# Selecting 16 or 8 of 64 code columns of `up` by one-hot matmuls instead of GpSimd gathers

### What does this kernel compute?

```python
# block 2 (I = 1376, H = 512, CS = 8, CB = 8192)
Wg = codebook[idx_gate].reshape(I, H)     # idx_gate: (1376, 64)
Wu = codebook[idx_up].reshape(I, H)       # idx_up:   (1376, 64)
Wd = codebook[idx_down].reshape(H, I)     # idx_down: (512, 172)
h = silu(x @ Wg.T) * (x @ Wu.T)
out = h @ Wd.T
# whole: x = layernorm(x + attention(x)); x = layernorm(x + coded_ffn(x))
#        x = layernorm(x + linear_attention(x)); x = layernorm(x + int_ffn(x))
```

### What does the change do?

`up` loses its last 16 columns (tiles of parity 0) or 8 (parity 1) to the one-hot rounds, ahead of the 16 rounds of `down`: 20 or 18 rounds a tile. The result goes straight into the free end of the staged row (or of the gathered row, in the last tile). The candidates of a group lie as 8 x 16 instead of 16 x 8, laid out on the host in `book_rows`, so that the sum over 16 reads neighbours. Staging and loading of `up` move only the gathered columns, in a transfer of their own. The table of masks has 80 columns instead of 64.

```diff
+PICKED_UP = (16, 8)
+ROUND = SEQ // P
+def up_columns(par):
+    return D // CODE - PICKED_UP[par]
+def rounds_of(par):
+    return (D // CODE + PICKED_UP[par]) // ROUND
+def gathered_up_to(t, par):
+    pair = up_columns(0) + up_columns(1)
+    half = pair // 2
+    return t * half + (up_columns(0) if par == 0 else pair - half)
+def rounds_before(t, par):
+    pair = rounds_of(0) + rounds_of(1)
+    half = pair // 2
+    return t * half + (rounds_of(0) - half if par else 0)
...
-                        for c in range(N_CODES):
+                        for c in range(N_CODES if k == 0 else up_columns(par)):
...
-                NIDX = ROUND * ROUNDS
+                NIDX = max(PICKED_UP) + D // CODE
...
-                        e.dma_start(stage[par][:, 0:2, :], wdram[bass.ds(tiles2, 2), :, :].rearrange("k p c -> p k c")
+                        cols = up_columns(par) * CODE
+                        e.dma_start(stage[par][:, 0, :], wdram[bass.ds(tiles2 if isinstance(t, int) else e.snap(tiles2), 1), :, :].rearrange("k p c -> (k p) c")
+                                    ).then_inc(done, 16)
+                        e.dma_start(stage[par][:, 1, 0:cols],
+                                    wdram[bass.ds(tiles2 + 1 if isinstance(t, int) else e.snap(tiles2 + 1), 1), :, 0:cols].rearrange("k p c -> (k p) c")
...
+                    if k == 1:
+                        e.wait_ge(pick["reduced"], rounds_before(t, par) + PICKED_UP[par] // ROUND)
                     if k == 2:
-                        e.wait_ge(pick["reduced"], (t + 1) * ROUNDS)
+                        e.wait_ge(pick["reduced"], rounds_before(t, par) + rounds_of(par))
...
-                    for q in range(ROUNDS):
+                    for q in range(rounds):
                         pick_rows(q)
...
+                    def picked_rows(q):
+                        if q >= up_rounds:
+                            return down_rows[:, (q - up_rounds) * w:(q - up_rounds + 1) * w]
+                        first = up_columns(par) * CODE + q * w
+                        rows = gathered_rows[:, 1, :] if is_int(t, FT - 1) else stage[par][:, 1, :]
+                        return rows[:, first:first + w]
...
-                        e.tensor_tensor(masked_f[:, q % 2, :].rearrange("p (a b) -> p a b", b=CODE),
-                                        banks[G_BANK + q % 2][:].rearrange("p (a b) -> p a b", b=CODE),
-                                        entry_hot.rearrange("p a b -> p (a b)")[:, q * ROUND * LO:(q + 1) * ROUND * LO]
-                                        .unsqueeze(2).to_broadcast([P, ROUND * LO, CODE]), ALU.mult
+                        e.tensor_tensor(masked_f[:, q % 2, :].rearrange("p (g k l) -> p g k l", g=ROUND, k=CODE),
+                                        banks[G_BANK + q % 2][:].rearrange("p (g k l) -> p g k l", g=ROUND, k=CODE),
+                                        entry_hot[:, at + q * ROUND:at + (q + 1) * ROUND, :]
+                                        .unsqueeze(2).to_broadcast([P, ROUND, CODE, LO]), ALU.mult
                                         ).then_inc(pick["masked"], 1)
...
-                        e.tensor_reduce(down_rows[:, q * w:(q + 1) * w].rearrange("p (g k) -> p g k", g=ROUND),
-                                        masked_f[:, q % 2, :].rearrange("p (g l k) -> p g k l", g=ROUND, l=LO),
+                        e.tensor_reduce(picked_rows(q).rearrange("p (g k) -> p g k", g=ROUND),
+                                        masked_f[:, q % 2, :].rearrange("p (g k l) -> p g k l", g=ROUND, k=CODE),
                                         AX.X, ALU.add).then_inc(pick["reduced"], 1)
...
+    book_rows = a["L0_codebook"].reshape(-1, P, 16, CODE).transpose(1, 0, 3, 2).reshape(P, -1, 16 * CODE)
```

More of the change, by code:

```diff
@@ L132, in base, with build @@
         return g * self.per[kind] + (self.first[kind] - self.per[kind])
-def build(nc, x, w_q, w_k, w_v, w_o, codebook, idx, qkv_w, out_w, gate_w, norm_w, decay,
+def up_columns(par):
[10 more added lines that the diff above has]
+    return t * half + (rounds_of(0) - half if par else 0)
+def build(nc, x, w_q, w_k, w_v, w_o, codebook, book_rows, idx, picked_idx, qkv_w, out_w, gate_w, norm_w, decay,
           wf_gate, wf_up, wf_down, scales, out, wdram, phases="ABCD"):
@@ L759, in gather_gpsimd, with write, body @@
             def gather_gpsimd(e):
[L762 to L767, removed]
+                def write(k, t, par):
+                    cols = N_CODES if k == 0 else up_columns(par)
+                    e.wait_ge(gathered[k], 16 * ((t + 1) * N_CODES if k == 0 else gathered_up_to(t, par)))
+                    e.dma_start(wdram[bass.ts(t * 2 + k, 1), :, 0:cols * CODE].rearrange("a p c -> (a p) c"),
+                                gathered_rows[:, k, 0:cols * CODE]).then_inc(written[k], 16)
+                def body(t, par, first, last):
                     m = FLAST if last else P
@@ L789, in body @@
                                 if k and not last:
-                                    write(0, t)
+                                    write(0, t, par)
                                     load_idx(e, 0, t + 1, idx_loaded)
                                 elif not k and not first:
-                                    write(1, t - 1)
+                                    write(1, t - 1, 1 - par)
                                     load_idx(e, 1, t, idx_loaded)
[L795 to L798, removed]
+                body(0, 0, True, False)
+                with e.Fori(0, (FT - 3) // 2) as i:
+                    body(i * 2 + 1, 1, False, False)
+                    body(i * 2 + 2, 0, False, False)
+                body(FT - 2, 1, False, False)
+                body(FT - 1, 0, False, True)
             engines["gpsimd"].append(gather_gpsimd)
@@ L805, in mlp @@
             if coded:
-                cut_r, cut_f, (cut_b, cut_h), close = arenas(name, 10240, 9600, 6200)
+                cut_r, cut_f, (cut_b, cut_h), close = arenas(name, 10240, 9984, 6216)
             else:
@@ L816, in mlp @@
             if coded:
-                ROUND = SEQ // P
-                ROUNDS = KB * (P // CODE) // ROUND
-                NIDX = ROUND * ROUNDS
+                NIDX = max(PICKED_UP) + D // CODE
                 book = cut_f(HI_BLOCKS, LO * CODE)
@@ L866, in load @@
                     rows = t * P if isinstance(t, int) else e.snap(t * P)
-                    tiles2 = t * 2 if isinstance(t, int) else e.snap(t * 2)
+                    tiles2 = t * 2
                     now = t if isinstance(t, int) else e.snap(t)
@@ L875, in load @@
                         e.sem_inc(may_load, 1)
-                        e.dma_start(codes_d.bitcast(I32), idx[bass.ds(now, 1), 2, :, :].rearrange("a p c -> (a p) c")
+                        e.dma_start(codes_d.bitcast(I32), picked_idx[bass.ds(now, 1), :, :].rearrange("a p c -> (a p) c")
                                     ).then_inc(pick["codes_loaded"], 16)
@@ L903, in sync @@
                     arena_left(e)
-                    e.dma_start(book, codebook.rearrange("(b p l) k -> p b (l k)", p=P, l=LO)
-                                ).then_inc(pick["book_loaded"], 16)
+                    e.dma_start(book, book_rows).then_inc(pick["book_loaded"], 16)
                 tiles(e, load)
-            per_load = 16 if coded else 48
+            per_load = 32 if coded else 48
             def dest(k, par, lo):
@@ L934, in turn @@
                     if k < 2 and is_int(t, FT - 1):
-                        e.wait_ge(gathered[k], FT * 16 * N_CODES)
+                        e.wait_ge(gathered[k], 16 * (FT * N_CODES if k == 0 else gathered_up_to(t, par)))
                     elif k == 0:
@@ L952, in gather @@
                 def gather(t, par):
+                    rounds = rounds_of(par)
+                    before = rounds_before(t, par)
+                    at = max(PICKED_UP) - PICKED_UP[par]
                     def spread_rows(q):
-                        if late(t * ROUNDS + q, 2):
-                            e.wait_ge(pick["spread_copied"], t * ROUNDS + q - 1)
+                        if late(t * rounds + q, 2):
+                            e.wait_ge(pick["spread_copied"], before + q - 1)
                         for g in range(ROUND):
-                            c = q * ROUND + g
+                            c = at + q * ROUND + g
                             op = e.matmul(banks[U_BANK + q % 2][:, g * P:(g + 1) * P],
@@ L965, in pick_rows @@
                     def pick_rows(q):
-                        e.wait_ge(pick["hot"], t * ROUNDS + q + 1)
-                        if late(t * ROUNDS + q, 2):
-                            e.wait_ge(pick["masked"], t * ROUNDS + q - 1)
+                        e.wait_ge(pick["hot"], before + q + 1)
+                        if late(t * rounds + q, 2):
+                            e.wait_ge(pick["masked"], before + q - 1)
                         for g in range(ROUND):
@@ L988, in gather @@
```

(89 more changed lines are left out.)

### What did one profiled run look like?

The page is one execution under the profiler, slowest core; times in us unless marked ns, Lnnn a source line. Parts: engine busy times, 40 slices in busy tenths (PEclk is TensorE's granted clock), DMA queues, the critical chain, the costliest instruction groups (busy, mean ns, idle before and its releaser), DMA issues.

```text
span 3239.8 us, 57977 instructions
## 1 busy us (share of the span) xinstructions
PE 2900.2 (90%) x20804; PEld 2487.4 (77%) x20804; DVE 1930.6 (60%) x4124; ACT 1274.1 (39%) x2378; POOL 1683.9 (52%) x1706
## 2 busy tenths in 40 slices
PE   7999999999799999953537499999999999999898
PEld 6888888887789888852526388888888888888686
DVE  5666766665878888751516345555555555555656
ACT  3444544444221111210001265555555555555321
POOL 7777777777777777777777422222222222222000
PEclk9999999999899999986768699999999999999899
DMA  3111111110111110101010111111111111110111
GB/s 82 40 40 39 26 39 20 39 20 8 26 22 16 16 16 10 16 8 14 8 14 4 34 39 39 55 42 39 39 45 52 39 39 39 58 39 26 49 41 41
DMA packets 166371, 103.62 MB, mean 32 GB/s; under 512 B 57776, under 2 KB 142256, under 8 KB 166224
## 3 DMA queue, kind: packets, MB, share of 16 engines
q1 hardware_dynamic: 118928, 89.92, 9.2%
q0 software_dynamic: 47296, 11.63, 4.3%
HBM read 94.09 MB, written 7.34 MB: 31 GB/s over the span
## 4 chain that ended last, share of the span: by engine, by line
PE 42%; POOL 41%; issue 14%; DVE 1%; DMA 1%; ACT 0%; POOLq 0%; SPq 0%; DVEq 0%; ACTq 0%
POOL gathered_rows L784 41%; PE bank L391 14%; PE bank L392 14%; PE bank L393 14%; DMA gathered_rows<-in_codebook_dram,codes_at 1%; PE bank L1421 1%; POOL coded_weights_dram L764 0%; DVE acc L1154 0%; POOL codes_at L349 0%; DVE stats L232 0%; DVE x_lo L222 0%; DVE acc L245 0%; DMA plain_c<-in_gate_w_dram 0%; DVE acc L1685 0%; ACT x_hi L281 0%
## 5 line engine op out<-in xcount | busy, mean ns | idle before, releaser
L784 POOL DMA_INDIRECT gathered_rows<-in_codebook_dram,codes_at x1408 | 1359.3, 965 | 425.8 <-issue 421.7
L972 PE MATMUL bank<-bf_code 128*128 128x128 bf16 x8448 | 506.2, 220 | 12.9 <-DVE bf_code L1228 11.7
L1691 POOL TENSOR_TENSOR rounded_c<-plain_c,rounded_c 128x512 fp32r<-128x512 f32 x128 | 174.5, 1364 | 639.9 <-ACT rounded_c L1500 639.8
L972 PEld LDWEIGHTS bank<-bf_code 128*128 128x128 bf16 x8448 | 478.9, 98 | 35.1 <-DVE bf_code L1228 19.1
L391 PE MATMUL bank<-x_hi,rounded_c 128*128 128x512 f32 x1024 | 414.0, 404 | 5.9 <-DVE x_lo L222 3.0
L393 PE MATMUL bank<-x_hi,rounded_c 128*128 128x512 f32 x1024 | 405.2, 396 | 0.0
L392 PE MATMUL bank<-x_lo,rounded_c 128*128 128x512 f32 x1024 | 404.8, 395 | 0.0
L1597 DVE TENSOR_TENSOR plain_c<-plain_c,bank 128x512 f32<-128x512 f32 x256 | 174.7, 682 | 231.9 <-PE bank L393 231.9
L391 PE MATMUL bank<-rounded_a 128*128 128x512 f32 (+3 forms) x768 | 274.5, 357 | 10.6 <-DVE rounded_a L723 8.1
L1110 ACT ACTIVATE fp_code<-bank 128x512 f16<-128x512 f32 x176 | 105.0, 597 | 450.6 <-PE bank L961 446.0
L392 PE MATMUL bank<-rounded_a 128*128 128x512 f32 (+3 forms) x768 | 266.9, 347 | 0.0
(11 more groups left out here) (144 smaller groups left out, 5699.7 us busy)
## 6 DMA issues: line engine op xcount, KB each, us to landing
plain_c<-in_qkv_w_dram SPq DMA_DIRECT2D x96, 256.0 KB, 3.4
gathered_rows<-in_codebook_dram,codes_at POOLq DMA_INDIRECT x1408
plain_a<-in_w_q_dram SPq DMA_DIRECT2D x8, 1024.0 KB, 5.3
plain_a<-in_w_o_dram SPq DMA_DIRECT2D x8, 1024.0 KB
plain_c<-in_gate_w_dram SPq DMA_DIRECT2D x32, 256.0 KB, 2.8
plain_c<-in_out_w_dram SPq DMA_DIRECT2D x32, 256.0 KB, 2.7
plain_c<-in_decay_dram SPq DMA_DIRECT2D x32, 256.0 KB, 2.7
coded_weights_dram<-gathered_rows POOLq DMA_DIRECT2D x20, 256.0 KB, 2.4
```

What stands on the lines that cost most here:

```text
L784: e.indirect_dma_start(gathered_rows[0:m, k, c * CODE:(c + 1) * CODE], None, codebook, bass.IndirectOffsetOnAxis(ap=codes_at[0:m, k, c:c + ...
L972: op = e.matmul(banks[G_BANK + q % 2][:, g * P:(g + 1) * P], row_hot[:, q % 2, b, g * P:(g + 1) * P], part[:, b, :], start=(b == 0 and n = ...
L1691: e.tensor_tensor(c_lo[k], c_stage[k], c_hi[k].bitcast(F32), ALU.subtract).then_inc(c_ready[k], 1)
```

### How fast was the old version?

| | before |
|---|---|
| time, median of 3 runs | 3241.83 us (3240.92 to 3242.26) |
| span of the profiled execution, which is its own time here | 3239.8 us |
| PE / PEld busy | 2900.2 us (90%) / 2487.4 us (77%) |
| DVE / ACT / POOL busy | 1930.6 / 1274.1 / 1683.9 us |
| mean granted TensorE clock | 0.951 |
| chain that ended last | PE 42%, POOL 41%, issue 14% |

### What did the forecast say?

The prediction took gathers to bound the coded stage before the change and TensorE after it: -235 us of waits + 105 us of rounds = -130, with 10 us of restarts -140, giving 3102 us, range 3080 to 3128.

### Did it help?

The edit saved 5.0% of the run time.

The kernel with the change takes 3078.43 us (median of 4 runs, 3074.16 to 3084.49) where the kernel before takes 3242.05 us (4 runs): a ratio of 0.9497, 95% interval 0.9485 to 0.9509, 163.6 us less.

The account below looks back on a forecast made before the run.

Parts of the forecast that it names:

- The main cause: Coded feed-forward stage: GpSimd's gathers and TensorE's 234.8 us of waits for their data, not arithmetic, set the stage's end.
- The sum for the selection: Coded stage: 235 us of waits vanish, 105 us of rounds are added, 10 us of restarts go: -140 us.
- waits of 235 us: Coded stage: TensorE's waits before transposes, 180.2 us for staged rows and 54.6 us for the last tile, would vanish.
- 34 more rounds at 3.1 us: Coded stage: selecting 136 columns adds 34 rounds to 176, at 3.1 us each, 105 us more on TensorE.
- three restarts at a low clock: Coded stage: TensorE's three restarts after idling at half clock should go, counted as 10 us for all.
- the new layout's price: VectorE's part of a selecting round: summing neighbouring elements should lower its last part; no gain in us was entered.
- The 3.25 us of the prediction: VectorE's share of a selecting round: 4 x 0.369 + 0.686 + 1.089 = 3.25 us.
- The last gather was forecast near 1643 us: GpSimd's chain: 136 gathers fewer at 1.27 us each take off 172 us, so the last comes near 1643 us.
- the walk through the tiles: Coded stage: TensorE arrives at tile 8 near 1516 us, tile 9 near 1600, the last near 1690, each behind its gathers.
- The prediction's rival: Selecting rounds: new layout slows VectorE's multiply and sum by 1.1 us, costing 231 us, about 3333 us; chance of slower 0.03.

### Why was the prediction right in direction and too small?

**The main cause was named and holds.** The stage with the coded weights ended when GpSimd's gathers ended; TensorE waited 234.8 us for gathered data. The change takes 136 of 1408 gathers away, the last gather starts at 1649.6 us in place of 1815.6 us, those waits are gone from the trace, and the kernel takes 163.6 us less, 3078.4 us. With only 88 gathers taken away (8 columns in every tile) the kernel took 3133.1 us and TensorE waited 77.9 us again; and with the whole change and 80 gathers fewer still (8 of the 64 columns of `gate` fetched for the first tile only, TensorE's work unchanged) 3083.7 us, not faster than the whole change. That brackets it: on one side the gathers set the end, on the other TensorE's own work.

**The sum for the selection came out right, in part by luck.** It was: waits of 235 us vanish, 34 more rounds at 3.1 us cost 105 us, three restarts at a low clock are worth 10 us, together 140 us. With the selection alone, the candidates left in their old places, the kernel took 3102.6 us, 139.4 us less than before. Two of its terms were too large by nearly the same amount, one a cost and one a gain. Rounds that carry nothing else came 2.98 us apart in that run, so 34 of them cost about 101 us and not 105. The restarts, where TensorE takes up work at a low clock after a wait, cost nearer 6.5 us than 10: from the first transposes after each wait to the next step took 5.7, 4.5 and 10.2 us before (the first two up to the next transposes, the third up to the first product of `down`), and 3.1, 3.1 and 7.6 us in unbroken stretches. The 10 us at a granted clock of 0.61 from which that term was estimated still held 2.6 us of the wait itself.

**The step that failed is the new layout's price.** The prediction noted that a sum over neighbours should shorten VectorE's part of a round, but entered no gain for it: it priced the rounds at 3.1 us and let the 176 old rounds stay as long as they were. The whole change is 24.2 us faster than the selection alone, nearly all of the 23.6 us by which the forecast was too high; in the profiled executions the stage is 22.0 us shorter. The sum itself fell from 1.088 to 0.686 us.

Of these 22.0 us, 13.2 come from 36 rounds, four in each of nine tiles. Three of the four carry a residual sum but no product of `down`: VectorE is busy in them without a gap with either layout, and they went from 3.45 to 3.07 us on average, nearly the whole 0.40 us by which the sum is shorter. The fourth, behind them, went from 2.84 to 2.52 us. Another 6.3 us come from the 127 rounds without a residual sum, which in a stretch without other work went from 2.98 to 2.90 us. The 36 rounds with both a residual sum and a product of `down` brought only 1.0 us: they took 3.70 us and take 3.67. The last 1.6 us lie between the tiles' rounds.

The rows of the kernel before could have told it. In a stretch without waits VectorE was busy about 18.4 / 15 + 17.4 / 16 + 11.0 / 16 = 3.0 us a round with comparisons, sums and masking products, a little more than the 2.90 us that a round takes in the kernel after, where TensorE has no gap between rounds. The 3.25 us of the prediction add mean durations of comparisons that overlap, but even so they stood above the 3.1 us at which it priced a round.

**The two parts do not add.** The layout alone left the time where it was: 3241.2 us, ratio 0.9998 [0.9988, 1.0007], with TensorE's waits for gathered data grown from 234.8 to 253.0 us. On top of the selection the same layout is worth 24.2 us, since TensorE and VectorE then set the stage's length, and no longer the gathers.

**A smaller miss.** The last gather was forecast near 1643 us, 172 us earlier; it starts 166 us earlier, 1.22 us for each gather taken away and not 1.27. TensorE was forecast to arrive at the last tile near 1690 us, 47 us behind its gathers. With the selection alone it turned that tile's first rows at 1670.5 us, so the walk through the tiles was about 20 us too slow. It did not fit the forecast's own sum either: 22 us of work follow that arrival, so 1690 us means a stage end near 1712 us, where 140 us less means 1695 us. The layout brought the arrival forward by another 24 us, to 1646.3 us. TensorE needs the last gathered rows at 1654.0 us, about 2 us after they land if they take 2.34 us as before: 16 and 8 columns bring the two engines to the end almost together.

The prediction's rival, a layout that slows VectorE's round by 1.1 us and costs 231 us, did not come: the masking product takes 0.69 us as before.

### What carries over to other kernels?

When work moves from the engine that sets the end to one that waits for it, forecast the time at which each of the two arrives, with the added work at its price in that stretch; the balance is where both arrive together, and on either side of it the price per unit differs (here 48 gathers more cost 54.6 us, and 80 fewer gained nothing). A speed-up of the waiting engine's work that is worth nothing today belongs in the sum as soon as the same change takes the wait away. Where two engines' parts of a round lie within some tenths of a microsecond, shortening either must be priced over all rounds, old ones too.

### What did the runs show of the hardware?

VectorE's sum of 128x512 float32 into 128x32 took 1.088 us when its 16 summands lay 8 words apart and 0.686 us when they lay side by side, 0.79 ns more per element read. The Trainium skill, "Vector Engine (DVE) Microarchitecture Reference", section 5.2 Measured stream behaviour on trn2, says that a port runs at the full rate only while its elements come in runs of at least two adjacent 4-byte words that start on an 8-byte boundary; for an exclusive-or of two sources it has 1.73 against 1.054 ns per column when one source hops 4 KiB at every element. By that the sum had to gain, and the trace agrees in direction: 1088 and 686 ns, for a hop of 8 words.

The masking product, whose mask was repeated along the innermost dimension before and along a middle one after, took 0.687 us with the old views and 0.690 us with the new ones.

One gather of 128 rows of 8 floats kept GpSimd busy for 0.970 us on average in the kernel after, and at the end of the stage one followed another every 1.22 us.
